# Node table as two float32r parts instead of three bf16 parts in a graph kernel

## The edit

The number of parts (SPLITS) goes from 3 to 2. The parts and the one-hot tiles are float32r, a 4-byte format, in place of bf16, so that each part carries more bits. To make room in SBUF, the separate tile for the remainders (`atab`) is now `val`, and the two `hT` tiles are views of the gather buffers `gat`; their memsets on GpSimd stand behind layer 0's gathers and wait for the last sum.

```diff
--- before.py
+++ after.py
@@ -10,6 +10,7 @@
 F16 = mybir.dt.float16
 BF16 = mybir.dt.bfloat16
 I32 = mybir.dt.int32
+F32R = mybir.dt.float32r
 U8 = mybir.dt.uint8
 AX_X = mybir.AxisListType.X
 BIG = 3.0e38
@@ -38,7 +39,7 @@
     G = T - Q
     Z = 5
     H = A // Z
-    SPLITS = 3
+    SPLITS = 2
     SUB = 4
     NS = -(-Q // SUB)
     SLOT = 256
@@ -81,17 +82,18 @@
         rows = [sb(f"rows{s}", [P, T, D]) for s in range(2)]
         keyraw = [sb(f"keyraw{s}", [P, Q * P], F16) for s in range(2)]
         keyb = [sb(f"keyb{s}", [P, ODD * (KEYW + 2)], F16) for s in range(2)]
-        onehot = [sb(f"onehot{s}", [P, H, Q * P], BF16) for s in range(2)]
-        parts = sb("parts", [P, H, SPLITS, Z * D], BF16)
+        onehot = [sb(f"onehot{s}", [P, H, Q * P], F32R) for s in range(2)]
+        parts = sb("parts", [P, H, SPLITS, Z * D], F32R)
         picked = sb("picked", [P, Q, D])
 
         xin = sb("xin", [P, A, D])
         cen = sb("cen", [P, A, D])
         hid = sb("hid", [P, A, D])
         val = sb("val", [P, A, D])
-        atab = sb("atab", [P, A, D])
+        atab = val
         nstat = sb("nstat", [P, 4, A])
-        hT = [sb(f"hT{g}", [65, Z * P]) for g in range(2)]
+        hT = [gat[g][0:65].rearrange("p t f -> p (t f)")[:, 0:Z * P] for g in range(2)]
+        assert Z * P <= G * D
         wcat = sb("wcat", [65, 2 * D])
         eps_t = sb("eps_t", [P, 1])
         ln_eps = sb("ln_eps", [P, 1])
@@ -344,12 +346,6 @@
             nc.gpsimd.iota(fixsel[:], [[1, A2 * P]], base=0, channel_multiplier=0, allow_small_or_imprecise_dtypes=True
                            ).then_inc(numbers_done, 1)
 
-            for g in range(2):
-                nc.gpsimd.memset(hT[g][:], 0.0).then_inc(hT_set, 1)
-                pool.wait_ge(hT_set, 2 * g + 1)
-                nc.gpsimd.memset(hT[g][64:65, :], 1.0).then_inc(hT_set, 1)
-                pool.wait_ge(hT_set, 2 * g + 2)
-
             pool.wait_ge(blocks_ready, 1)
             nc.gpsimd.tensor_scalar(group_i, group_i, float(Z), None, ALU.mult).then_inc(masks_made, 1)
             pool.wait_ge(masks_made, 1)
@@ -374,6 +370,14 @@
                     for s in range(2):
                         gather_chunk(L, i, s)
 
+                if L == 0:
+
+                    pool.wait_ge(summed, CHUNKS)
+                    for g in range(2):
+                        nc.gpsimd.memset(hT[g], 0.0).then_inc(hT_set, 1)
+                        pool.wait_ge(hT_set, 2 * g + 1)
+                        nc.gpsimd.memset(hT[g][64:65, :], 1.0).then_inc(hT_set, 1)
+                        pool.wait_ge(hT_set, 2 * g + 2)
                 for s in range(2):
                     pool.wait_ge(stored[L][s], 16 * (PAIRS + 1 + s))
                 pool.wait_ge(end_ready, 1)
```

## The computation

```python
N_NODES, N_EDGES, D = 3125, 103125, 48          # src, dst sorted by dst, with self loops
h = relu(layernorm(x))
m = relu(h[src] + edge_attr)                     # layer 0
x = x + (1 + eps) * h + segment_sum(m, dst)
h = relu(layernorm(x))                           # layer 1
e = (h[dst] - h[src]) @ theta_w.T + theta_b + (h @ phi_w.T + phi_b)[src]
x = x + where(isneginf(segment_max(e, dst)), 0, segment_max(e, dst))
```

## The kernel as it stood

| | before |
|---|---|
| median of 3 runs | 1306.93 us (1306.13 to 1307.65) |
| the profiled execution's own time | 1307.64 us |
| its span | 1305.8 us |
| TensorE matmul busy | 1179.8 us (90%) |
| TensorE weight load busy | 1115.6 us (85%) |
| GpSimd busy | 926.9 us (71%) |
| VectorE busy | 908.4 us (70%) |
| ScalarE busy | 513.1 us (39%) |

### Its profile

How to read it: one execution, slowest core, us unless ns; L and a number is a source line. 1 busy time by engine, 2 the same in 40 slices (tenths; PEclk the granted TensorE clock), 3 DMA queues, 4 the chain that set the end, 5 groups by cost and what they waited for, 6 DMA issues and landing times.

```text
span 1305.8 us, 27738 instructions
## 1 busy us (share of the span) xinstructions
PE 1179.8 (90%) x11183; PEld 1115.6 (85%) x11183; DVE 908.4 (70%) x1621; ACT 513.1 (39%) x489; POOL 926.9 (71%) x953
## 2 busy tenths in 40 slices
PE   2899999999999999996448999999999999999970
PEld 1799999999999999985437999999999999999960
DVE  9687878787878787874544667676767676767643
ACT  3153535353535353533221434343434344444320
POOL 6777777777777777774256777777777777777716
PEclk9899999999999999997558999999999999999975
DMA  6043433333333333323011232323232222223111
GB/s 171 17 126 95 123 97 118 102 112 108 105 115 103 117 104 117 96 76 98 29 26 38 59 94 57 95 57 94 60 91 71 80 78 74 80 72 89 48 52 34
DMA packets 63537, 110.39 MB, mean 85 GB/s; under 512 B 31042, under 2 KB 46114, under 8 KB 63520
## 3 DMA queue, kind: packets, MB, share of 16 engines
q1 hardware_dynamic: 33632, 87.18, 19.3%
q0 software_dynamic: 29888, 23.01, 10.4%
HBM read 68.47 MB, written 41.65 MB: 84 GB/s over the span
## 4 chain that ended last, share of the span: by engine, by line
PE 42%; POOL 35%; issue 13%; DVE 4%; DMA 3%; ACT 2%; SPq 0%; POOLq 0%; DVEq 0%
PE banks L861 42%; POOL gat L366 30%; POOL val L384 3%; DMA keyraw<-key_d 2%; POOL mask L359 1%; DVE state L624 1%; ACT rows L449 1%; SPq L284 0%; DMA val<-scan_d,end_i 0%; ACT msg L463 0%; DMA scan_d<-rows 0%; DVE onehot L613 0%; DMA gat<-table_d,idx 0%; DVE picked L643 0%; PE banks L912 0%
## 5 line engine op out<-in xcount | busy, mean ns | idle before, releaser
L861 PE MATMUL banks<-parts,onehot 128*128 128x240 bf16 x10920 | 1136.3, 267 | 44.7 <-DVE onehot L613 26.1
L861 PEld LDWEIGHTS banks<-parts,onehot 128*128 128x128 bf16 x10920 | 1072.4, 98 | 103.4 <-DVE onehot L613 26.1
L366 POOL DMA_INDIRECT gat<-table_d,idx x442 | 438.6, 992 | 134.7 <-issue 134.7
L366 POOL DMA_INDIRECT attr<-table_d,idx x442 | 417.1, 944 | 149.6 <-issue 132.6
L613 DVE TENSOR_SCALAR onehot<-keyb 128x1792 bf16<-128x1792 f16 x260 | 270.7, 1074 | 14.2 <-ACT keyb L400 14.2
L463 ACT ACTIVATE msg<-attr 128x1488 f32<-128x1488 f32 x52 | 145.1, 2790 | 245.8 <-DVE attr L643 223.7
L449 ACT COPY rows<-state 128x1488 f32<-128x1488 f32 (+2 forms) x54 | 146.4, 2715 | 154.4 <-DVE state L624 154.4
L624 DVE TENSOR_TENSOR_SCAN state<-banks,msg 128x1536 f32<-128x1536 f32 x52 | 174.5, 3356 | 1.8
L643 DVE COPY_PREDICATED picked<-mine,banks 128x192 f32<-128x192 uint8 (+1 forms) x416 | 144.3, 347 | 14.3
L643 DVE COPY_PREDICATED attr<-mine,banks 128x192 f32<-128x192 uint8 (+1 forms) x416 | 144.1, 346 | 14.3
L639 DVE COPY attr<-banks 128x192 f32<-128x192 f32 x104 | 34.1, 328 | 165.2 <-PE banks L861 165.2
(11 more groups left out here) (122 smaller groups left out, 212.6 us busy)
## 6 DMA issues: line engine op xcount, KB each, us to landing
scan_d<-rows SPq DMA_DIRECT2D x50, 744.0 KB, 3.6
keyraw<-key_d SPq DMA_DIRECT2D x52, 448.0 KB
attr<-in_edge_attr_dram SPq DMA_DIRECT2D x24, 744.0 KB
gat<-table_d,idx POOLq DMA_INDIRECT x442
attr<-table_d,idx POOLq DMA_INDIRECT x442
val<-scan_d,end_i POOLq DMA_INDIRECT x50, 2.4
scan_d<-rows SPq DMA_DIRECT2D x2, 384.0 KB, 2.3
attr<-in_edge_attr_dram SPq DMA_DIRECT2D x1, 738.2 KB
```

Of the source, the lines that this page charges most:

```text
L366: nc.gpsimd.indirect_dma_start(out=to[:, t, :], out_offset=None, in_=table_d[L].ap(), in_offset=bass.IndirectOffsetOnAxis(ap=idx[s][:, t:t ...
L861: last_one = nc.tensor.matmul(ps_gat[j % 2][:, o, 0:Z * D], onehot[s][:, h, q * P:(q + 1) * P], parts[:, h, n, :], start=(h == 0 and o % 2 ...
```

## A guess before measuring

GpSimd's gathers (21.93 us a chunk) and TensorE's matmuls (21.7) were taken to run level, layer 0 bound by GpSimd, layer 1 by TensorE. Layer 0 unchanged and 7.5 us off layer 1's end: 1306.9 - 7.5 = 1299 us, range 1290 to 1650.

## On the chip

Slower: a run takes 3.1% more time than it did.

The changed kernel takes 1348.24 us (1347.26 to 1348.73) against 1307.16 us (1306.13 to 1307.65) before: 41 us more, a ratio of 1.0314 with a 95% interval of 1.0297 to 1.0332. Its profiled execution has a span of 1346.9 us.

What follows compares the result with a forecast made beforehand.

Steps and rivals of the forecast that it cites:

- The step that failed: VectorE, each chunk: five one-hots of 1.07 us each should not get longer by their 4-byte output.
- doubled one-hots: VectorE, each chunk: if the five one-hots took twice the time, VectorE, busy 17 of 21.9 us, would touch the limit.
- wide upper arm: Whole kernel: range up to 1650 us, kept for slow float32r matmuls on TensorE; slower had chance 0.37.
- Layer 0: forecast unchanged: Layer 0: GpSimd's chain runs to 562 us, TensorE is not on it, so the layer should keep its time.
- Layer 1: forecast 7.5 us shorter: Layer 1's end: last message could start at about 1247.5 instead of 1255.1 us, about 7.5 us off the end.
- The forecast's mechanism: Layer 1: with 140 matmuls a chunk instead of 210, the last message follows GpSimd's last gather, issued at 1241.6 us.
- that landing: Layer 1's last gather: its data lands 5.1 us later, as in layer 0, so the message starts at about 1247.5 us.
- The estimate for a float32r matmul with its weights: TensorE: 107 ns at 2.4 GHz, from f32 pairs of 215 ns at 1.2 GHz; 140 make 15 us a chunk.
- The rival of 200 ns a matmul: TensorE: two-cycle columns or unhidden weight loads, 28 us a chunk, 6.2 us over before, about 1630 us; slower 0.37 overall.
- the one of four cycles a column: TensorE: moving 4-byte columns at four cycles each would make the kernel nearly 3000 us; no chance of its own given.

## Review

### Why the forecast was wrong

**The main cause.** VectorE makes 260 one-hot tiles, five for each of the 52 chunks, and each such instruction takes 2007 ns in place of 1074, because its output is 4 bytes wide. It reads 2-byte keys as 7 rows of 256 and writes one run of 1792; with 2-byte output it ran at 1.67 elements a ns, with 4-byte output at 0.89. The kernel before with nothing changed but 4-byte keys (three bf16 parts as ever) had 2007 ns one-hots too, and took 1343.2 us against 1305.7. The changed kernel with its one-hots shortened to about 1.07 us (half the columns each, the rest of the change kept, the shared tiles and the moved memsets too) took 1295.8 us against 1307.8 before. So, with float32r and two parts in place, slow one-hots cost 1348.2 - 1295.8 = 52.4 us, and all else in the change saves about 12.

The Trainium skill ("VectorE: DVE Perf Modes", section "What auto-detection actually checks") says that two elements a cycle need either 16-bit tensors throughout, or one source and a destination in SBUF whose outermost counts are both even or equal. This case agrees with it: 7 rows against one run of 1792 leave only the first way, and a 4-byte output or a 4-byte key shuts it (1074 to 2007 ns both times); with the keys of the changed kernel in one even run the second way was open again (1123 ns).

**The step that failed.** The forecast said that the five one-hots of a chunk "should not get longer by their 4-byte output". They got 0.93 us longer each, 4.7 us a chunk; the forecast's sum had that term at nothing. The forecast had named doubled one-hots as bringing VectorE to its limit, yet gave that no price, and took its wide upper arm, up to 1650 us, from slow matmuls. That 1348.2 us lies inside this range is luck: neither end of it came from VectorE. A row of the trace before did show a tensor_scalar with 4-byte output at 1.7 elements a ns:

```profile
619.06 1.95 DVE L701 TENSOR_SCALAR fixsel<-fixsel,flag 128x3328 f32<-128x3328 f32 x1
```

But that one has one even run on both sides. The layout, not the type alone, had to be compared.

**Layer 0: forecast unchanged, measured 34.5 us longer** (the end of its chunks, 678.9 against 644.4 us). The forecast had reasoned that layer 0 keeps its time because TensorE isn't on its path; it overlooked that VectorE comes onto it. VectorE was busy about 17 us of 21.9 a chunk. With 4.7 us more it is busy 92% of 23.4 us; the longest of its waits in the rest is for the message on ScalarE (17.3 us in 450). Row indices for later gathers are copied after VectorE's sum, so GpSimd, which waited for no semaphore in this stretch before, stands still 2.5 us a chunk. In the kernel before with 4-byte keys, at the granted clock of 1.00 in this stretch, layer 0 lost 35.6 us: this part is VectorE alone.

**Layer 1: forecast 7.5 us shorter, measured 6.5 us longer** (582.9 against 576.4 us, from GpSimd's first gather to its first fetch of a last row). The forecast's mechanism, that TensorE's work ends sooner until the last gather's data is what the last message waits for, holds where one-hots are short: with two bf16 parts alone the kernel took 9.0 us less, and the last message started 2.5 us after the start of the last gather. For that landing the forecast had taken 5.1 us from layer 0, and it added them to 1241.6 as 1247.5; they count from the gather's start, so its own row gives 1246.7. With slow one-hots, TensorE works faster than VectorE frees its buffers and stands idle 3.3 us in a row. The granted clock then falls to 0.50, 1.2 GHz, in the next burst, just the burst that VectorE waits for. This timeline of TensorE and VectorE in the changed kernel shows it (L865 are the lookup's matmuls, L617 the one-hots, L643 the first copy of a pick):

```profile
960.43 2.51 PE L865 MATMUL banks<-parts,onehot 128*128 128x240 f32 x20 [0.39 <-DVE attr L647]
...
966.00 3.94 DVE L617 TENSOR_SCALAR onehot<-keyb 128x1792 fp32r<-128x1792 f16 x2
966.23 15.42 PE L865 MATMUL banks<-parts,onehot 128*128 128x240 f32 x120 [3.29 <-DVE attr L647]
...
972.67 0.36 DVE L643 COPY attr<-banks 128x192 f32<-128x192 f32 x1 [1.35 <-PE banks L865]
```

and its windows of 1 us around it (stretch and length, busy us of PE, PEld, DVE, ACT and POOL, then the granted clock):

```profile
965.00:966.00 1.00, 0.00 (x0) 0.00 (x0) 0.93 (x3) 0.00 (x0) 0.69 (x2) 1.00 0.37 94
966.00:967.00 1.00, 0.77 (x4) 0.77 (x5) 1.00 (x2) 0.00 (x0) 0.69 (x2) 0.70 0.06 6
967.00:968.00 1.00, 1.00 (x7) 1.00 (x7) 1.00 (x2) 0.00 (x0) 0.69 (x2) 0.50 0.16 20
...
969.00:970.00 1.00, 1.00 (x8) 1.00 (x7) 1.00 (x2) 0.00 (x0) 0.91 (x1) 0.60 0.21 25
970.00:971.00 1.00, 1.00 (x12) 1.00 (x11) 0.90 (x4) 0.00 (x0) 0.69 (x2) 1.00 0.18 23
```

The first 40 matmuls of the burst take 6.4 us, in the next chunk 7.5. VectorE waited 41.8 us for them in 480 us. Filling that idle time with 28 matmuls a chunk whose results nobody reads held the clock at 1.00, brought those 40 matmuls to 4.9 us and gave back 16 us (1332.2 us), nearly all of layer 1's loss against short one-hots (582.9 to 566.2 us; 565.4 with short ones). A low clock alone is harmless here: with two bf16 parts it was 0.857 and the kernel was faster. Two bf16 parts with slow one-hots, at 0.858, also kept layer 1 at 566.7 us. There TensorE stands idle 3.8 us in a row and the clock falls to 0.50 as well, but the 40 matmuls behind it take 5.8 to 5.9 us, and VectorE's wait is 27.7 us in place of 41.8. Why float32r tips it and bf16 doesn't is so far argued, not shown: its matmuls are longer, 111 ns at full clock (20 weight loads in 2.32 us, the last of 0.21) against 98 (20 in 1.96), and no run changed that length alone with the one-hots slow.

**TensorE: forecast right.** The estimate for a float32r matmul with its weights was 107 ns, half of what an f32 pair took at 1.2 GHz; measured were 111. The rival of 200 ns a matmul, 1630 us, did not come about, nor did the one of four cycles a column, which by the forecast's own sum is about 3080 us and not "nearly 3000".

### What to carry to other kernels

Before a tile's type is widened to save work on one engine, look at the engine that writes the tile: its instruction may fall to half its pace (here from 1.67 elements a ns to 0.89), and rows of the same form (types, rows and gaps) must say what the new form costs, not a row of the same operation in another layout. Where two engines run at one pace of 21.9 us a chunk and a third is busy 17 of them, 4.7 us more on the third weigh more than a third of the work taken off the first. The fast form that uses an even layout is no way out where GpSimd issues gathers all the time: it made each one-hot cheap and the kernel 94 us slower than before.

### What the runs showed of the hardware

- VectorE lengthens gathers on GpSimd in two of its forms. With the keys in one even run, one-hots lengthened most of the gathers that they met, from 0.94 to between 1.3 and 1.7 us, and the kernel took 1400.0 us. Already before the change, one gather a chunk in layer 0 took 1.6 to 1.8 us, beside a tensor_tensor add over two SBUF operands; the gather of 301.31 us, which took 1.65 us, started in the first of these adds, while the second left its gather at 0.94 us:

```profile
301.14 1.01 DVE L654 TENSOR_TENSOR attr<-attr,gat 128x816 f32<-128x816 f32 x1 [1.23 <-DMA gat<-table_d,idx]
...
303.27 0.94 POOL L366 DMA_INDIRECT gat<-table_d,idx  x1 [0.30 <-issue]
303.55 0.86 DVE L659 TENSOR_TENSOR attr<-attr,picked 128x672 f32<-128x672 f32 x1
```

  From 130 to 640 us all 19 long gathers had started within such an add and ended 0.82 us after it; where the add started later than the gather, the gather kept its 0.94 us. A one-hot in the even layout that started 0.1 to 0.5 us after the gather did lengthen it, to 0.12 us beyond the one-hot's end (in the kernel with even keys, one-hot 313.39 to 314.46, gather 312.86 to 314.58). The Trainium skill ("SBUF — State Buffer", section "SBUF: two separate sides") says that VectorE and GpSimd take one shared pair of ports by an exclusive lock: VectorE in a two-port mode, or with two SBUF inputs against a GpSimd operation that reads SBUF. The trace agrees on the two forms; that whoever starts first keeps the pair for its whole instruction it doesn't bear out, as the gather of 312.86 us was first and was lengthened. The odd layout of the keys in the kernel before keeps its one-hots out of it, at 1074 ns and with gathers of 0.94 us.
- A float32r matmul of 240 columns goes at 111 ns with 128 x 128 4-byte weights, of which the load has 211 ns on record against 98 in bf16: nearly the pace of bf16 all the same.
- TensorE's granted clock fell to 0.50 in the burst after 3.3 us of idle time, and 28 more matmuls a chunk, 3.3 us of them, kept it at 1.00 and made the kernel 16 us faster.
